# A Swin block on one core: MLP data turned by VectorE in 32x32 blocks, and the small steps of the norms placed anew

### Which function is being tuned?

```python
y = _layernorm(x, g1, b1)                       # over the 32 channels, biased variance
y = jnp.roll(y, (-SH, -SW), axis=(1, 2))
xw = windows(y)                                 # (B*16, 128, 32)
qkv = (xw @ qkv_w + qkv_b)...                   # q is scaled by 8 ** -0.5
attn = jnp.einsum('bhid,bhjd->bhij', q, k) + bias + mask
attn = jax.nn.softmax(attn, axis=-1)
o = jnp.einsum('bhij,bhjd->bhid', attn, v) @ proj_w + proj_b
x = x + roll_back(unwindow(o))
z = _layernorm(x, g2, b2)
z = jax.nn.gelu(z @ fc1_w + fc1_b, approximate=False) @ fc2_w + fc2_b
return x + z
```

### What was edited?

Four things are done.

- The second norm's data is no longer transposed by TensorE and copied. VectorE transposes yn in 32x32 blocks straight into yT2: 32 tokens against the 32 channels of a window make one block, so channels come to lie on the partitions, four groups of tokens below one another. Which token lies where is all the same to the MLP, since it acts on each token alone, and the same transpose undoes the order.
- The MLP's result is turned back in the same way, by VectorE from PSUM into m_tok, in place of the bias add into SBUF and TensorE's transposes. The bias of fc2 is added beforehand to the residual image by GpSimd (add_mlp_bias). fc2's outputs go to pav and pch in turn.
- For the first norms of images 3 to 7 and the second norms of images 0 to 5, VectorE only reduces; GpSimd makes the small mean and variance tiles (mean_of, variance_of).
- The steps s in which norms, remainders, squares and the high, middle and low parts are issued are changed, on all four engines, and in the MLP stage the order of TensorE's and VectorE's instructions.

```diff
...
@@ -118,10 +118,8 @@
             return ps2 if j in (1, 3) else ps1
 
         def mlp_home(m, lo):
-            return pav if m < B - 1 else (Q1 if lo else Q0)
-
-        def out_home(lo):
-            return pav if lo else pch
+            return (pav, pch)[m % 2] if m < B - 1 else (Q1 if lo else Q0)
+
 
         d_x = [sem(f"d_x{b}") for b in range(B)]
         d_par, d_reli, d_relj = two("d_par"), sem("d_reli"), sem("d_relj")
...
@@ -326,6 +324,18 @@
             values_home(0)
             pool.wait_ge(half_ready, 1)
 
+            def mean_of(t):
+                i, seq = t
+                pool.wait_ge(sum_done[i], seq + 1)
+                after(pool, xc_done[i], seq)
+                pool.tensor_scalar(mean[:, i, :], ssum[:, i, :], 1.0 / C, None, ALU.mult).then_inc(mean_done[i], 1)
+
+            def variance_of(t):
+                i, seq = t
+                pool.wait_ge(vsum_done[i], seq + 1)
+                after(pool, rstd_done[i], seq)
+                pool.tensor_scalar(var[:, i, :], vsum[:, i, :], 1.0 / C, EPS, ALU.mult, ALU.add).then_inc(var_done[i], 1)
+
             def center(t, n):
                 i, seq = t
                 pool.wait_ge(mean_done[i], seq + 1)
...
@@ -360,6 +373,11 @@
                 pool.wait_ge(xc_done[first_norm(b)[0]], first_norm(b)[1] + 1)
                 pool.tensor_tensor(per_window(img(b)), per_window(img(b)),
                                    pb[:].unsqueeze(1).to_broadcast([128, WPI, C]), ALU.add).then_inc(xpb_done, 1)
+
+            def add_mlp_bias(m):
+                pool.wait_ge(xc_done[1], m + 2)
+                pool.tensor_tensor(per_window(img(m)), per_window(img(m)),
+                                   P("fc2b").unsqueeze(1).to_broadcast([128, WPI, C]), ALU.add).then_inc(xmb_done, 1)
 
             power(first_norm(0))
             power(first_norm(1))
...
@@ -379,22 +397,30 @@
                         low_part(1, i)
                 if s == 0 and 0 <= b - 2 < B - 2:
                     scale(second_norm(b - 2))
-                if s == 2 and b < B:
-                    add_proj_bias(b)
-                if s == 2 and b + 3 < B:
+                if s == 1 and 0 <= b - 2 < B - 2:
+                    add_mlp_bias(b - 2)
+                if s == 1 and b + 3 < B:
+                    mean_of(first_norm(b + 3))
                     center(first_norm(b + 3), b + 3)
                 if s == 2 and n < B:
                     low_part(n, 0)
-                if s == 4 and b + 3 < B:
+                if s == 2 and b < B:
+                    add_proj_bias(b)
+                if s == 4 and 0 <= b - 1 < B - 2:
+                    mean_of(second_norm(b - 1))
+                    center(second_norm(b - 1), b - 1)
+                if s == 4 and n < B:
+                    low_part(n, 1)
+                if s == 5 and b + 3 < B:
+                    variance_of(first_norm(b + 3))
                     power(first_norm(b + 3))
-                if s == 5 and n < B:
-                    low_part(n, 1)
-                if s == 5 and 0 <= b - 1 < B - 2:
-                    center(second_norm(b - 1), b - 1)
-                if s == 6 and b + 3 < B:
                     scale(first_norm(b + 3))
                 if s == 7 and 0 <= b - 1 < B:
+                    if b - 1 < B - 2:
+                        variance_of(second_norm(b - 1))
                     power(second_norm(b - 1))
+                if p == PAIRS:
+                    add_mlp_bias(B - 2)
 
             i, seq = second_norm(B - 1)
             pool.wait_ge(xc_done[i], seq + 1)
...
@@ -409,18 +436,26 @@
             dve.memset(zero[:], 0.0).then_inc(zero_ready, 1)
             dve.memset(k_rows[:, 0, :].bitcast(fp32), 0.0).then_inc(zero_k[0], 1)
 
-            def means(t, n):
+            def sums(t, n):
                 i, seq = t
                 after(dve, xc_done[i], seq)
                 dve.tensor_reduce(ssum[:, i, :], per_window(img(n)), AX.X, ALU.add).then_inc(sum_done[i], 1)
+
+            def means(t, n):
+                i, seq = t
+                sums(t, n)
                 dve.wait_ge(sum_done[i], seq + 1)
                 dve.tensor_scalar(mean[:, i, :], ssum[:, i, :], 1.0 / C, None, ALU.mult).then_inc(mean_done[i], 1)
 
-            def variances(t):
+            def square_sums(t):
                 i, seq = t
                 dve.wait_ge(sq_done[i], seq + 1)
                 after(dve, rstd_done[i], seq)
                 dve.tensor_reduce(vsum[:, i, :], per_window(sq[:, i, :]), AX.X, ALU.add).then_inc(vsum_done[i], 1)
+
+            def variances(t):
+                i, seq = t
+                square_sums(t)
                 dve.wait_ge(vsum_done[i], seq + 1)
                 dve.tensor_scalar(var[:, i, :], vsum[:, i, :], 1.0 / C, EPS, ALU.mult, ALU.add).then_inc(var_done[i], 1)
 
...
@@ -476,20 +513,21 @@
                 dve.tensor_tensor(xs, xs, pch[:, 0:256].rearrange("p (t g c) -> p t g c", t=2, g=NG),
                                   ALU.add).then_inc(x2_done, 1)
 
-            def mlp_out(m, lo=0, hi=512):
+            def mlp_tokens(m, lo=0, hi=512):
                 dve.wait_ge(fc2_done, m + 1 + lo // 256)
-                after(dve, mlp_done, m)
-                dve.tensor_scalar(mT2[:, lo:hi], mlp_home(m, lo)[:, lo:hi], P("fc2b"), None, ALU.add).then_inc(mT2_done, 1)
+                after(dve, res_done, m)
+                dve.transpose(m_tok[:, lo:hi], mlp_home(m, lo)[:, lo:hi]).then_inc(mtok_done, 1)
 
             def add_residual(m, lo=0, hi=512):
-                dve.wait_ge(mlp_done, m + 1 + lo // 256)
+                dve.wait_ge(mtok_done, m + 1 + lo // 256)
+                dve.wait_ge(xmb_done, m + 1)
                 after(dve, d_out[m % 2], 16 * (m // 2))
-                dve.tensor_tensor(res[:, m % 2, lo:hi], out_home(lo)[:, lo:hi], img(m)[:, lo:hi], ALU.add).then_inc(res_done, 1)
-
-            def copy_yT2(m, src):
+                dve.tensor_tensor(res[:, m % 2, lo:hi], m_tok[:, lo:hi], img(m)[:, lo:hi], ALU.add).then_inc(res_done, 1)
+
+            def channels_second(m):
                 i, seq = second_norm(m)
-                dve.wait_ge(yTp_done[i], seq + 1)
-                dve.tensor_copy(yT2[:, m, :], src).then_inc(yT2_done, 1)
+                dve.wait_ge(yn_done[i], seq + 1)
+                dve.transpose(yT2[:, m, :], yn[:, i, :]).then_inc(yT2_done, 1)
 
             def square(t):
                 i, seq = t
...
@@ -552,20 +590,22 @@
                 n = b + 2
                 if p % 4 == 0 and 0 <= (p - 8) // 4 < OCTETS:
                     add_attention((p - 8) // 4)
-                if s == 1 and 3 <= b + 3 < B:
+                if s == 0 and 3 <= b + 3 < B:
                     dve.wait_ge(d_x[b + 3], 16)
-                    means(first_norm(b + 3), b + 3)
+                    sums(first_norm(b + 3), b + 3)
                 if p % 4 == 2 and 0 <= (p - 6) // 4 < OCTETS:
                     normalize((p - 6) // 4)
-                if p >= 0 and n < B and s in (1, 4):
-                    remainder(n, s // 4, (Q1, Q0)[s // 4])
+                if p >= 0 and n < B and s in (1, 3):
+                    remainder(n, s // 2, (Q1, Q0)[s // 2])
+                if s == 6 and 0 <= b - 2 < B - 2:
+                    channels_second(b - 2)
                 if s == 4 and 0 <= b - 1 < B - 2:
                     dve.wait_ge(x2_done, 2 * b)
-                    means(second_norm(b - 1), b - 1)
+                    sums(second_norm(b - 1), b - 1)
                 if s == 5 and 3 <= b + 3 < B:
-                    variances(first_norm(b + 3))
+                    square_sums(first_norm(b + 3))
                 if s == 7 and 0 <= b - 1 < B - 2:
-                    variances(second_norm(b - 1))
+                    square_sums(second_norm(b - 1))
                 if s == 7 and b == B - 1:
                     scale(second_norm(b - 1))
                 if p < 0:
...
@@ -582,27 +622,26 @@
                     variances(second_norm(b - 1))
 
             add_attention(OCTETS - 2)
-            copy_yT2(B - 2, ps2[:, 0:512])
+            channels_second(B - 2)
             copy_oT(OCTETS - 1)
             normalize(OCTETS - 1)
-            mlp_out(0)
             copy_onT(OCTETS - 1)
+            mlp_tokens(0)
             add_attention(OCTETS - 1)
             dve.wait_ge(x2_done, OCTETS)
             means(second_norm(B - 1), B - 1)
             center(second_norm(B - 1), B - 1)
-            mlp_out(1)
             add_residual(0)
+            mlp_tokens(1)
             variances(second_norm(B - 1))
             add_residual(1)
             for m in range(2, B - 1):
-                mlp_out(m)
+                mlp_tokens(m)
                 add_residual(m)
-                if m == B - 4:
-                    copy_yT2(B - 1, ps2[:, 0:512])
+                if m == B - 5:
+                    channels_second(B - 1)
             for half in range(2):
-                mlp_out(B - 1, 256 * half, 256 * (half + 1))
-            for half in range(2):
```

(98 more changed lines are left out.)

### What did one profiled run look like?

One profiled execution on the slowest core, in us unless ns is written; L12 is line 12 of the kernel. 1 busy time (PEld: TensorE's weight loads), 2 busy tenths in 40 slices (PEclk: granted clock), 3 DMA queues, 4 the chain that ended last, 5 costly groups with the idle time before them and its releaser, 6 DMA issues.

```text
span 242.8 us, 8095 instructions
## 1 busy us (share of the span) xinstructions
PE 213.5 (88%) x3344; PEld 121.5 (50%) x3344; DVE 166.4 (69%) x268; ACT 148.4 (61%) x219; POOL 110.2 (45%) x77
## 2 busy tenths in 40 slices
PE   0176489899999999999999999999999999988983
PEld 0143233465565556655665665566556655533331
DVE  5856546575886879687868785777676666557553
ACT  8362235666774777576667766766545665597660
POOL 6636982164309841891388068520801430403500
PEclk9999657999999999999999999999999999999998
DMA  6828635545504632263264035304610000001222
GB/s 196 224 67 255 183 126 180 176 136 178 155 7 155 196 99 74 84 188 109 90 185 125 10 123 165 113 9 156 199 49 1 4 5 5 3 0 43 96 107 102
DMA packets 25495, 26.57 MB, mean 109 GB/s; under 512 B 3744, under 2 KB 22944, under 8 KB 25344
## 3 DMA queue, kind: packets, MB, share of 16 engines
q1 hardware_dynamic: 24356, 25.08, 32.9%
q10 hardware_dynamic: 1104, 0.99, 1.5%
HBM read 17.01 MB, written 8.78 MB: 106 GB/s over the span
## 4 chain that ended last, share of the span: by engine, by line
issue 35%; PE 34%; POOL 19%; DVE 4%; ACT 3%; DMA 2%; ACTq 1%; POOLq 0%; DVEq 0%
PE pav L856 5%; POOL rstd L341 5%; PE ps L823 5%; POOL parts L355 4%; POOL xc L333 4%; PE ps L836 3%; PE ps L791 3%; PE ps L873 2%; POOL yn L348 2%; PE pch L935 2%; POOL X L361 2%; PE pav L887 2%; PE pch L923 2%; ACT prob L653 2%; PE ps L809 2%
## 5 line engine op out<-in xcount | busy, mean ns | idle before, releaser
L454 DVE TENSOR_REDUCE negm<-ps 128x8 f32<-128x1024 f32 x64 | 78.0, 1221 | 29.2 <-PE ps L809 28.9
L653 ACT ACTIVATE prob<-ps 128x1024 f32<-128x1024 f32 x64 | 65.4, 1022 | 28.8 <-PE ps L836 28.8
L341 POOL TENSOR_TENSOR rstd<-var,neghalf 128x16 f32<-128x16 f32 x16 | 47.0, 2936 | 73.5 <-DVE var L425 73.4
L823 PE MATMUL ps<-rel_j,id_b 96*32 96x512 bf16 x512 | 40.1, 387 | 2.3 <-ACT prob L653 2.3
L856 PE MATMUL pav<-prob,va 128*32 128x128 f32 x1024 | 41.2, 279 | 0.0
L856 PEld LDWEIGHTS pav<-prob,va 128*32 128x32 f32 x1024 | 24.1, 109 | 13.1 <-issue 6.3
L809 PE MATMUL ps<-k_rows,q_rows 64*128 64x128 bf16 x512 | 25.9, 223 | 4.1 <-DMA k_rows<-slots 4.0
L791 PE MATMUL ps<-rel_i,ident_b 64*64 64x512 bf16 x256 | 27.2, 415 | 0.2 <-DVE negm L454 0.2
L836 PE MATMUL ps<-q_rows,k_rows 64*128 64x128 bf16 x512 | 25.6, 220 | 0.1
L355 POOL TENSOR_TENSOR parts<-rest,parts 128x512 bf16<-128x512 f32 x16 | 18.5, 1159 | 15.2 <-ACT parts L637 15.2
L648 ACT ACTIVATE m_hi<-pq 16x128 bf16<-16x128 f32 x32 | 8.4, 264 | 25.7 <-PE pq L779 25.7
(11 more groups left out here) (108 smaller groups left out, 308.3 us busy)
## 6 DMA issues: line engine op xcount, KB each, us to landing
slots<-parts SPq DMA_DIRECT2D x24, 256.0 KB, 2.5
q_rows<-slots SPq DMA_DIRECT2D x42, 128.0 KB
k_rows<-slots SPq DMA_DIRECT2D x42, 128.0 KB
X<-x_tok SPq DMA_DIRECT2D x8, 256.0 KB, 3.7
y_tok<-res SPq DMA_DIRECT2D x7, 256.0 KB, 2.0
q_rows<-slots SPq DMA_DIRECT2D x12, 64.0 KB, 2.4
k_rows<-slots ACTq DMA_DIRECT2D x12, 64.0 KB, 2.5
q_rows<-m_hi SPq DMA_DIRECT2D x32, 4.0 KB
```

What stands on the lines that cost most here:

```text
L341: pool.tensor_tensor(rstd[:, i, :], var[:, i, :], neghalf[:], ALU.pow).then_inc(rstd_done[i], 1)
L454: dve.tensor_reduce(dst, first_home(j)[:].rearrange("p (a u n) -> p a u n", u=2, n=TOK), AX.X, ALU.max, negate=True).then_inc(max_done, 1)
L653: act.activation(prob[:, j % NPROB, :], ps2[:], ACT.Exp).then_inc(exp_done, 1)
L823: pe.matmul(ps2[32 * c:32 * (c + 1), 512 * e:512 * (e + 1)], id3_b[0:96, :], rel_j[0:96, c, e].unsqueeze(2).to_broadcast([96, 2, 2, TOK]), ...
```

### How long did it take before?

| what | value |
|---|---|
| median of 3 runs | 244.12 us (243.93 to 245.58) |
| time of the profiled execution | 244.59 us |
| its span | 242.8 us |
| TensorE matmul busy | 213.5 us (88%) |
| VectorE busy | 166.4 us (69%) |
| ScalarE busy | 148.4 us (61%) |
| GpSimd busy | 110.2 us (45%) |
| granted TensorE clock, mean | 0.968 |

### What was predicted before the run?

The prediction took TensorE's order of work to set the pace in the loop and TensorE to be the limit in the MLP stage. From 244.1 us, gains of 2.5 and 6 made 235.6 us, range 232.3 to 239.3.

### Did it help?

Faster: a run takes 3.8% less time than it did.

The kernel after takes 235.5 us, median of four runs (234.58 to 236.25); the kernel before, run beside it, 244.85 us (243.93 to 245.72). The ratio is 0.962, with a 95% interval from 0.956 to 0.967. The span of the profiled execution fell from 242.8 to 232.8 us.

What follows compares the result with a forecast made beforehand.

Steps and rivals of the forecast that it cites:

- The total: Whole kernel: 244.1 us less 2.5 and 6 makes 235.6 us; faster by over 1% was given 0.93.
- 2.5 us in the loop: Loop: gain counted from TensorE's transposes leaving it, 2.5 us of their 3.6 us.
- 6 in the MLP stage: MLP stage: about 6 us gained, from shorter images (3), waits that go (about 1) and the end (1.8).
- six groups of transposes leave the loop, 3.6 us, and 2.5 of it count as gained: Loop: steps that wait for an exponential or row maximum keep their length, so 2.5 of 3.6 us is gained.
- The small means and variances on GpSimd are off the path: Loop: claimed that these small operations, put on GpSimd, are off the path; no size of their own given.
- the period per image: MLP stage: without TensorE's transposes an image takes 2.1 to 2.2 us instead of 2.65; six images gain 3 us.
- the waits ahead of them: MLP stage: the seventh image's wait for image 7's late transposes and waits around the first residuals go, about 1 us.
- The end: From last fc2 to last residual add: 2.3 us instead of 4.1, 1.8 us less.
- The rival of the prediction: VectorE's float32 block transpose from PSUM takes three times another pass; stage gain gone, 246 us; no separate chance given.

### Why the prediction came out: the total was right, two terms and one step were not

**The total.** 235.6 us was forecast and 235.5 measured, a ratio of 0.962 (0.956 to 0.967). The gain was to be 2.5 us in the loop and 6 in the MLP stage. In the traces it was 4.6 in the loop and 4.5 behind the last exponential, 2.1 more and 1.5 less. The sum also started from 244.1 us, and the kernel before, run again beside the kernel after, took 244.85. That these three errors left 0.1 us is luck.

**What made the kernel faster.** Two causes of like size. In the MLP stage it is the block transposes on VectorE with the order of instructions that goes with them; what the order gives by itself was not separated. With both, and the old order of steps in the loop, the time behind the last exponential fell from 31.27 to 26.78 us, as in the whole change (26.80), and the kernel took 239.76 us. In the loop the main cause is that a pause of ScalarE went; that TensorE's transposes went adds to it. GpSimd centered the second norm behind a power of 2.9 us; ScalarE's square, and behind it the exponential, waited for it. Moving that one centering ahead of the power, with all else as before, took the loop from 151.79 to 150.00 us (kernel 243.15 us, ratio 0.992); block transposes alone took it to 150.87; both to 148.29; the whole change to 147.20. The kernel before has a control of its own: in images 5 and 6, where no first norm is left and so no power stands ahead of the centering, the step s = 6 took 2.70 us instead of 3.50 in images 2 to 4.

**The step that failed: six groups of transposes leave the loop, 3.6 us, and 2.5 of it count as gained.** In images 2 to 4 TensorE's transposes ran while ScalarE stood still, so taking them out alone shortened these images by 0.10 us in all, and the whole loop by 0.92. With ScalarE's pause gone first, they cost 0.30 us each (a step of 2.71 us with them, 2.40 without), 1.8 us for the six groups: half of their 0.60 us. Without them TensorE waits at that place for an exponential anyway, 0.22 us in the kernel after; the last 0.08 us are not accounted for. A busy share of 24.49 us in 25.00 was read as TensorE's order of work setting the pace; it did not show that in one step of eight another engine did. The prediction put the new order of steps at nothing, without a reason, and by itself, with TensorE's transposes left in, that order gave 2.56 us of the loop.

**"The small means and variances on GpSimd are off the path": wrong for the old order.** Put on GpSimd alone they made the kernel slower, 246.55 us, ratio 1.005 (1.003 to 1.007): the step s = 6 of an image grew by 0.57 us. The 0.26 us mean stands in front of the centering that ScalarE waits for, so that the centering starts 0.43 us behind the end of GpSimd's operation before it instead of right at it (0.47 us later), and that operation itself comes 0.10 us later, as the variance now stands in the same queue ahead of the power. They did shorten the step s = 1 of images 2 to 4 to 2.70 us from 2.90 to 3.05. There VectorE's mean of 128x16 took 0.74 to 0.76 us beside a GpSimd pass, and 0.17 elsewhere. From the timeline of the kernel before:

```profile
83.94 1.28 POOL L361 TENSOR_TENSOR X<-X,pb_full 128x512 f32<-128x512 f32 x1
...
84.48 0.76 DVE L417 TENSOR_SCALAR mean<-ssum 128x16 f32<-128x16 f32 x1
```

The mean ends at 85.24, as GpSimd's pass does (85.22). The Trainium skill, "SBUF — State Buffer", section "SBUF: two separate sides", says that a pair of ports is an exclusive lock between GpSimd's operations and those of VectorE that run in a 2-port mode or read two SBUF inputs, and that the later one blocks for the other's whole instruction; this row agrees. With only the centering moved, GpSimd's pass comes earlier, and the mean, still on VectorE, takes 0.17 us:

```profile
83.64 0.17 DVE L417 TENSOR_SCALAR mean<-ssum 128x16 f32<-128x16 f32 x1
```

The step s = 1 of images 2 and 4 is 2.70 us there too, so either way of keeping the mean clear of that pass shortens it, and the whole change has both. In the whole change the steps s = 6 and 7 are 2.40 and 3.19 us, as short as with block transposes and the centering ahead of the power but mean and variance left on VectorE: there the small operations cost nothing.

**MLP stage, the period per image: 0.2 us saved instead of 0.5.** 2.1 to 2.2 us was forecast from busy times of TensorE and ScalarE; it is 2.42. Neither is full: TensorE waits 0.29 us and ScalarE 0.31 us per image. A ring of two operations sets it. The GELU of an image's first half (1.11 us) frees the PSUM buffer for the next image's fc1, all four products of fc1 run side by side and end together (1.14 us), and then the next first GELU can start; with 0.15 us of handing over that makes 2.40 of the 2.42. Splitting fc1's wait, so that its first half need not wait for that GELU, brought the period to 2.20 us, though not the kernel below 235.5 (235.94 us), as VectorE then waited 1.76 us for an output buffer. That fc1's products run side by side is in the trace of the kernel after: pieces of 0.70 us for two PSUM tiles start at 219.91 and 219.92. The Trainium skill, "TensorE: Matmul & The Clock Gate", section "Part 3: Packing small matmuls — row/col tiling", says that matmuls of 32 rows in different row groups run concurrently; these two starts agree. From the last exponential to the last fc2 the gain was thus 2.7 us and not 4: about 1.4 from the six periods instead of 3, and about 1.3 from the waits ahead of them, where 1 was forecast.

**The end: right.** From the last fc2 to the last residual add 1.8 us was to be saved and 1.68 was (4.12 to 2.44), since a block transpose takes what another pass takes: 0.72 us for 128x512 out of PSUM, 0.70 out of SBUF, 0.45 for half of it. The rival of the prediction, a float32 block transpose out of PSUM that takes three times another pass, is out by these durations. The Trainium skill, "VectorE: DVE Perf Modes", section "The three transpose paths", calls VectorE's transpose one of independent 32x32 blocks; that was enough here since the MLP treats each token alone.

**What stays open.** The step s = 1 of image 3 took 3.05 us before, 3.47 with only the centering moved and 3.48 with that move and block transposes, against 2.69 with the whole change. In the two long cases TensorE waited 1.00 and 1.02 us for the transfer of a row maximum, which SyncE had issued about 4 us behind the image's first exponential, after seven other loads; with the whole change it was issued 1.23 us behind it. Which of the changes of order mended it was not isolated. The 0.94 us by which image 1 starts sooner in the trace after is a granted clock of 1.00 instead of 0.50 around 30 us, and no part of the change: with the same code up to there and the low clock image 1 starts at 59.69 us, in the kernel before at 59.74 and in the kernel after at 58.80.

### What carries over to other kernels?

Compare the same step in a repetition that has the work and in one that lacks it, before pricing that work's removal: image 1 had no transposes, and its last two steps took 6.25 us together, as long as the 6.28 of the images that had them, which says that something else held them. Where an engine's instructions are issued in a written order, a short operation others wait for must not stand behind a long one nobody waits for; here one moved line was worth 1.8 us. In a stage of a ring of buffers, sum the ring (operation that frees the buffer, operation that fills it, both hand-overs) next to the busy times; and after shortening it, look for the next buffer that comes free too late.

### What was not expected of the hardware?

- GpSimd takes 2.9 us for a power over 128x16 (3.3 us for one in the kernel after), and 0.20 to 0.26 us for a multiplication over the same tile: the power is dearer than any pass of it over 128x512 (1.04 to 1.28 us in the kernel before).
- A VectorE scaling of 128x512 that takes 0.69 us in the kernel before took 1.70 us in the kernel after, where GpSimd's new bias add (1.28 us, from 205.47) began just ahead of it. VectorE then had no pause until 208.84, and TensorE waited 1.17 us for the copy of the attention's output that came last in this stretch; whether that made the kernel longer was not tried.

```profile
205.47 1.28 POOL L379 TENSOR_TENSOR X<-X,par 128x512 f32<-128x512 f32 x1
...
205.60 1.70 DVE L475 TENSOR_TENSOR yn<-xc,rstd 128x512 f32<-128x512 f32 x1 [1.75 <-POOL rstd L351]
```
